# When the mask, constant and weight loads start, separate probability tiles, and another order of the same work in a fused attention and RWKV kernel

### Which function is being tuned?

```python
# x, ctx: (64, 64, 256)
q, k, v = x @ Wq + bq, ctx @ Wk + bk, ctx @ Wv + bv
attn = softmax(einsum("bkgld,bksd->bkgls", q, k) / sqrt(8) + mask, axis=-1)
out = einsum("bkgls,bksd->bkgld", attn, v) ... @ Wo + bo
x = layernorm(out + x) * gamma + beta                    # x0 in the kernel
xn = _ln(x, ln1_w, ln1_b);  sx = _token_shift(xn, state[:, i1])
xxx = tanh((xn + sx * maa_x) @ maa_w1)                   # five groups of 32
x5 = xn + sx * (maa_stack + xxx @ maa_w2)                # five mixes
w = exp(-exp(time_decay + tanh(x5[1] @ decay_w1) @ decay_w2))
r, k, v, g = x5[3] @ Wr.T, x5[0] @ Wk.T, x5[2] @ Wv.T, silu(x5[4] @ Wg.T)
def step(s, (r_t, k_t, v_t, w_t)):                       # 64 steps, state 8 x 8 a head
    a = k_t[:, :, :, None] * v_t[:, :, None, :]
    return a + w_t[:, :, :, None] * s, einsum("bhk,bhkd->bhd", r_t, u * a + s)
x = x + (groupnorm(outs) * gn_w + gn_b) * g @ Wo.T
xn2 = _ln(x, ln2_w, ln2_b);  sx2 = _token_shift(xn2, state[:, i0])
kk = square(relu((xn2 + sx2 * maa_k) @ Wk2.T));  rr = sigmoid((xn2 + sx2 * maa_r) @ Wr2.T)
x = x + rr * (kk @ Wv2.T)
```

### What does the change do?

Four things change. ScalarE loads its activation table first, waits until x of group 0 has landed, and then issues both masks and the first 128 columns of the constants. SyncE issues the weight load w1a ahead of x in tokens and of the broadcast rows. The probabilities of each group get one wide tile with a place for each of the 4 pairs, where two places took turns, and the maxima too; the wait of `masked` on the transposes of two pairs back is gone. The order of the calls of all four compute engines is another one: TensorE's is shown in full, the others as their first lines. The computation is the same.

```diff
--- before.py
+++ after.py
@@ -127,7 +127,7 @@
         for i in range(GROUPS):
 
             wide = arena(f"wide{i}",
-                         [("kbd", 2 * GROUP), ("q2", NB * P), ("prob0", 2 * GROUP), ("prob1", 2 * GROUP),
+                         [("kbd", 2 * GROUP), ("q2", NB * P), ("prob", 2 * NB * GROUP),
                           ("probT0", 2 * GROUP), ("probT1", 2 * GROUP)],
                          [("a", HS * CM), ("e", 2 * NB * (L + 1))])
 
@@ -141,7 +141,7 @@
                         [("sq2", CM), ("lnv2", CM), ("rstd2", CM), ("xhg", CM), ("ggb", CM), ("x2", CM),
                          ("xh2", CM), ("rr", CM), ("krelu", CM), ("res", CM), ("sx2", CM), ("xk", CM), ("xr", CM)])
             t = {**wide, **small, **mid}
-            t["mx"] = sb(f"mx{i}", 4 * KV)
+            t["mx"] = sb(f"mx{i}", 2 * NB * KV)
             t["mk"] = sb(f"mk{i}", NB * L)
             t["x0"] = sb(f"x0_{i}", CM)
             t["xb"] = sb(f"xb{i}", CM)
@@ -151,7 +151,6 @@
             t["row1"] = sb(f"row1_{i}", FIRST)
             t["restr"] = sb(f"restr{i}", REST)
             t["s0m"] = sb(f"s0m{i}", 4 * HS)
-            t["prob"] = [t["prob0"], t["prob1"]]
             t["probT"] = [t["probT0"], t["probT1"]]
             t["mix"] = [t["mix0"], t["mix1"], t["mix2"], t["mix3"], t["mix4"]]
...
@@ -209,10 +208,10 @@
 
         def scores(t, b, gp):
 
-            return t["prob"][b % 2][:, gp * GROUP:(gp + 1) * GROUP]
+            return t["prob"][:, (2 * b + gp) * GROUP:(2 * b + gp + 1) * GROUP]
 
         def maxima(t, b, gp):
-            n = 2 * (b % 2) + gp
+            n = 2 * b + gp
             return t["mx"][:, n * KV:(n + 1) * KV]
 
         def now(ap):
@@ -306,9 +305,9 @@
             load_w0(AT["wo"], AT["wo"] + W0_COLS["wo"], "wo_in")
             sp.dma_start(cst[:, P:CONST_COLS], consts[:, P:CONST_COLS]).then_inc(S["cst2_in"], 16)
             load_rows(0)
+            load_w1(0, AT["wr"], "w1a_in")
             load_xt(0)
             sp.dma_start(rowv_sb[:, :], rowv.broadcast_to([P, 3 * E])).then_inc(S["rows_in"], 16)
-            load_w1(0, AT["wr"], "w1a_in")
             load_rows(1)
             load_xt(1)
             load_w1(AT["wr"], AT["fv"] + W1_COLS["fv"], "w1b_in")
@@ -395,8 +394,8 @@
                 else:
                     pe.wait_ge(S["pt_ev"], n)
                 for p in range(4):
-                    at = gp * GROUP + p * P
-                    last = nc.tensor.transpose(T[i]["bank"][2][:, p * P:(p + 1) * P], T[i]["prob"][b % 2][:, at:at + P],
+                    last = nc.tensor.transpose(T[i]["bank"][2][:, p * P:(p + 1) * P],
+                                               scores(T[i], b, gp)[:, p * P:(p + 1) * P],
                                                C["ident"])
                 last.then_inc(S["tr_mm"], 1)
...
@@ -645,19 +644,19 @@
-            warm(0, 5); v_proj(0); k_proj(0); q_proj(0); qk(0, 0); k_proj(1); q_proj(1); tr(0, 0, 0); qk(0, 1)
-            tr(0, 0, 1); v_proj(1); tr(0, 1, 0); pv(0, 0); tr(0, 1, 1); centerw(0); tr(0, 2, 0); qk(1, 0)
-            tr(0, 2, 1); pv(0, 1); tr(0, 3, 0); pv(0, 2); tr(0, 3, 1); tr(1, 0, 0); qk(1, 1); pv(0, 3)
-            tr(1, 0, 1); wo(0, 0); wo(0, 1); tr(1, 1, 0); tr(1, 1, 1); pv(1, 0); tr(1, 2, 0); pv(1, 1)
-            tr1(0, 0); tr1(0, 1); tr(1, 2, 1); w1mm(0); tr(1, 3, 0); pv(1, 2); tr(1, 3, 1); w2mm(0, 0)
-            w2mm(0, 1); w2mm(0, 2); w2mm(0, 3); pv(1, 3); w2mm(0, 4); wo(1, 0); wo(1, 1); dec1(0); v1mm(0)
+            warm(0, 5); v_proj(0); k_proj(0); q_proj(0); qk(0, 0); q_proj(1); k_proj(1); tr(0, 0, 0); qk(0, 1)
+            v_proj(1); tr(0, 0, 1); pv(0, 0); tr(0, 1, 0); qk(1, 0); tr(0, 1, 1); centerw(0); tr(0, 2, 0)
+            pv(0, 1); tr(0, 2, 1); qk(1, 1); tr(0, 3, 0); pv(0, 2); tr(0, 3, 1); tr(1, 0, 0); pv(0, 3)
+            tr(1, 0, 1); wo(0, 0); wo(0, 1); tr(1, 1, 0); pv(1, 0); tr(1, 1, 1); tr(1, 2, 0); pv(1, 1)
+            tr(1, 2, 1); tr1(0, 0); tr1(0, 1); tr(1, 3, 0); w1mm(0); tr(1, 3, 1); pv(1, 2); w2mm(0, 0)
+            w2mm(0, 1); w2mm(0, 2); w2mm(0, 3); pv(1, 3); w2mm(0, 4); wo(1, 0); v1mm(0); dec1(0); wo(1, 1)
             k1mm(0); r1mm(0); dec2(0); vrep(0, 0); vrep(0, 1); tr1(1, 0); tr1(1, 1); gmm(0); w1mm(1); vrep(0, 2)
             w2mm(1, 0); w2mm(1, 1); w2mm(1, 2); w2mm(1, 3); rukmm(0); w2mm(1, 4); v1mm(1); dec1(1); vrep(0, 3)
-            k1mm(1); r1mm(1); vrep(1, 0); vrep(1, 1); dec2(1); gmm(1); acc(0, 0); vrep(1, 2); wob(0, 0)
-            acc(0, 1); wob(0, 1); varg(0, 0); vrep(1, 3); varg(0, 1); rukmm(1); wob(1, 0); wo1(0, 0); wo1(0, 1)
-            acc(1, 0); acc(1, 1); tr2(0, 0); varg(1, 0); wob(1, 1); tr2(0, 1); varg(1, 1); fkmm(0, 0); wo1(1, 0)
-            frmm(0, 0); wo1(1, 1); fvmm(0, 0); tr2(1, 0); fkmm(0, 1); frmm(0, 1); tr2(1, 1); fvmm(0, 1)
-            fkmm(1, 0); frmm(1, 0); fkmm(1, 1); fvmm(1, 0); frmm(1, 1); fvmm(1, 1)
+            k1mm(1); r1mm(1); dec2(1); vrep(1, 0); vrep(1, 1); gmm(1); acc(0, 0); vrep(1, 2); wob(0, 0)
+            rukmm(1); vrep(1, 3); acc(0, 1); varg(0, 0); wob(1, 1); wob(1, 0); wob(0, 1); wo1(0, 0); varg(0, 1)
+            acc(1, 0); acc(1, 1); varg(1, 0); tr2(0, 0); wo1(0, 1); varg(1, 1); wo1(1, 0); fkmm(0, 0); tr2(0, 1)
+            wo1(1, 1); frmm(0, 0); tr2(1, 0); fvmm(0, 0); fkmm(0, 1); frmm(0, 1); tr2(1, 1); fkmm(1, 0)
+            fvmm(0, 1); frmm(1, 0); fkmm(1, 1); frmm(1, 1); fvmm(1, 0); fvmm(1, 1)
...
@@ -693,8 +692,6 @@
                 if b == 0 and gp == 0:
                     dve.wait_ge(D["m_in"][i], 16)
                 dve.wait_ge(S["qk_mm"], n + 1)
-                if b >= 2:
-                    dve.wait_ge(S["tr_mm"], n - 3)
                 v.tensor_tensor(heads(scores(T[i], b, gp)), heads(score_bank(2 * (b % 2) + gp)[:, :]),
@@ -875,24 +872,24 @@
...
             v_ev(0); k_ev(0); kbdf(0, 0); masked(0, 0, 0); maxf(0, 0, 0); masked(0, 0, 1); masked(0, 1, 0)
-            maxf(0, 0, 1); masked(0, 1, 1); maxf(0, 1, 0); maxf(0, 1, 1); masked(0, 2, 0); maxf(0, 2, 0)
-            masked(0, 2, 1); k_ev(1); maxf(0, 2, 1); kbdf(1, 0); masked(0, 3, 0); masked(0, 3, 1); maxf(0, 3, 0)
...
+            masked(0, 1, 1); maxf(0, 0, 1); maxf(0, 1, 0); maxf(0, 1, 1); masked(0, 2, 0); masked(0, 2, 1)
+            k_ev(1); masked(0, 3, 0); kbdf(1, 0); masked(0, 3, 1); maxf(0, 2, 0); maxf(0, 2, 1); maxf(0, 3, 0)
...
@@ -1104,28 +1101,29 @@
 
 
             act.dma_start(w0_sb[:, 0:AT["wq"]], w0[:, 0:AT["wq"]]).then_inc(S["wk_in"], 16)
+            s.preload_act_table_set("natural_log_exp_and_others")
+            act.wait_ge(D["x_in"][0], 16)
             act.dma_start(T[0]["mk"][:, :], mask[0]).then_inc(D["m_in"][0], 16)
             act.dma_start(cst[:, 0:P], consts[:, 0:P]).then_inc(S["cst_in"], 16)
             act.dma_start(T[1]["mk"][:, :], mask[1]).then_inc(D["m_in"][1], 16)
 
-            s.preload_act_table_set("natural_log_exp_and_others")
             act.wait_ge(S["bqs"], 1)
             act.wait_ge(S["ready"], 1)
-            q_ev(0, 0); q_ev(0, 1); q_ev(0, 2); q_ev(0, 3); expo(0, 0, 0); q_ev(1, 0); q_ev(1, 1)
-            pt_ev(0, 0, 0); expo(0, 0, 1); q_ev(1, 2); q_ev(1, 3); expo(0, 1, 0); pt_ev(0, 0, 1); expo(0, 1, 1)
...
+            q_ev(0, 0); q_ev(0, 1); q_ev(0, 2); q_ev(0, 3); expo(0, 0, 0); q_ev(1, 0); pt_ev(0, 0, 0)
+            q_ev(1, 1); expo(0, 0, 1); q_ev(1, 2); expo(0, 1, 0); pt_ev(0, 0, 1); expo(0, 1, 1); q_ev(1, 3)
...
@@ -1270,14 +1268,14 @@
...
-            kbdg(0, 1); sub(0, 0, 0); row1f(0); s8uf(0); sub(0, 0, 1); sub(0, 1, 0); sub(0, 1, 1); sub(0, 2, 0)
-            sub(0, 2, 1); xbf(0); sub(0, 3, 0); sub(0, 3, 1); sub(1, 0, 0); kbdg(1, 1); sub(1, 0, 1)
...
+            kbdg(0, 1); sub(0, 0, 0); meanf(0); sub(0, 0, 1); sub(0, 1, 0); sub(0, 1, 1); kbdg(1, 1); row1f(0)
+            sub(0, 2, 0); sub(0, 2, 1); sub(0, 3, 0); sub(0, 3, 1); sub(1, 0, 0); sub(1, 0, 1); xbf(0)
...
```

More of the change, by code:

```diff
@@ L877, in _ @@
             v_ev(0); k_ev(0); kbdf(0, 0); masked(0, 0, 0); maxf(0, 0, 0); masked(0, 0, 1); masked(0, 1, 0)
-            maxf(0, 0, 1); masked(0, 1, 1); maxf(0, 1, 0); maxf(0, 1, 1); masked(0, 2, 0); maxf(0, 2, 0)
-            masked(0, 2, 1); k_ev(1); maxf(0, 2, 1); kbdf(1, 0); masked(0, 3, 0); masked(0, 3, 1); maxf(0, 3, 0)
-            maxf(0, 3, 1); v_ev(1); o_ev(0, 0); masked(1, 0, 0); maxf(1, 0, 0); masked(1, 0, 1); o_ev(0, 1)
-            masked(1, 1, 0); masked(1, 1, 1); maxf(1, 0, 1); maxf(1, 1, 0); o_ev(0, 2); maxf(1, 1, 1)
@@ new lines, in _ @@
+            maxf(0, 3, 1); masked(1, 0, 0); o_ev(0, 0); masked(1, 0, 1); masked(1, 1, 0); masked(1, 1, 1)
+            maxf(1, 0, 0); maxf(1, 0, 1); o_ev(0, 1); maxf(1, 1, 0); masked(1, 2, 0); maxf(1, 1, 1); v_ev(1)
+            o_ev(0, 2); maxf(1, 2, 0); masked(1, 2, 1); masked(1, 3, 0); masked(1, 3, 1); o_ev(0, 3)
+            maxf(1, 2, 1); maxf(1, 3, 0); residual0(0, 0); spread0(0, 0); residual0(0, 1); spread0(0, 1)
+            ugf(0, 0); ugf(0, 1); x0f(0, 0); o_ev(1, 0); spread1(0, 0); x0f(0, 1); spread1(0, 1); normal1(0, 0)
@@ new lines, in _ @@
```

(42 more changed lines are left out.)

### What does the profiler show before the change?

The page is one execution under the profiler, slowest core; times in us unless marked ns, Lnnn a source line. Parts: engine busy times, 40 slices in busy tenths (PEclk is TensorE's granted clock), DMA queues, the critical chain, the costliest instruction groups (busy, mean ns, idle before and its releaser), DMA issues.

```text
span 117.9 us, 2695 instructions; the slowest of 8 cores (115.0 to 117.9 us)
## 1 busy us (share of the span) xinstructions
PE 103.5 (88%) x1018; PEld 75.7 (64%) x1018; DVE 88.6 (75%) x175; ACT 71.0 (60%) x182; POOL 70.5 (60%) x81
## 2 busy tenths in 40 slices
PE   6967889688987879989999999979999997999990
PEld 5565667475855657667867787657354644888960
DVE  0023499957989985189927999999999997988632
ACT  1302149826978897994789686133713808849940
POOL 8004099883799935039951579999999920250070
PEclk9999999999999999999999999999999999999999
DMA  2999999940000000000000000000000000000022
GB/s 41 190 278 281 341 217 262 314 165 21 6 3 3 6 3 0 6 0 0 0 0 6 0 0 0 0 0 6 0 0 0 3 0 3 6 0 0 0 88 90
DMA packets 3469, 6.88 MB, mean 58 GB/s; under 512 B 896, under 2 KB 1920, under 8 KB 3200
## 3 DMA queue, kind: packets, MB, share of 16 engines
q1 hardware_dynamic: 2880, 6.17, 18.3%
q10 hardware_dynamic: 576, 0.54, 2.0%
HBM read 6.18 MB, written 0.52 MB: 57 GB/s over the span
## 4 chain that ended last, share of the span: by engine, by line
PE 53%; DMA 14%; DVE 12%; ACT 7%; issue 5%; SPq 5%; DVEq 0%; ACTq 0%
PE bank L323 48%; DMA w_sb<-w 14%; DVE wide L820 7%; PE bank L399 4%; ACT wide L918 1%; PE bank L438 1%; DVE wide L811 1%; ACT small L926 1%; DVE wide L825 1%; PE bank L611 1%; ACT small L928 1%; SPq L278 1%; DVE small L710 1%; SPq L286 1%; ACT wide L1067 1%
## 5 line engine op out<-in xcount | busy, mean ns | idle before, releaser
L323 PE MATMUL bank<-mid,w_sb 128*128 128x256 f32 (+3 forms) x160 | 27.2, 355 | 0.7 <-ACT mid L992 0.7
L323 PEld LDWEIGHTS bank<-mid,w_sb 128*128 128x128 f32 (+2 forms) x160 | 21.9, 183 | 5.9 <-issue 2.4
L1150 POOL TENSOR_TENSOR wide<-wide,mx 128x512 f32<-128x512 f32 x16 | 16.9, 1066 | 9.4 <-DVE mx L705 9.3
L1242 POOL TENSOR_TENSOR wide<-small,wide 128x1024 f32<-128x1024 f32 x7 | 16.7, 2401 | 3.8 <-DVE wide L820 3.8
L820 DVE TENSOR_TENSOR_SCAN wide<-bank,wide 128x512 f32<-128x512 f32 x16 | 18.4, 1204 | 0.3 <-ACT bank L1071 0.2
L323 PE MATMUL bank<-w_sb,mid 128*128 128x256 f32 x64 | 16.0, 388 | 0.0
L698 DVE TENSOR_TENSOR wide<-bank,mk 128x512 f32<-128x512 f32 x16 | 10.7, 684 | 5.1 <-PE bank L323 5.0
L323 PEld LDWEIGHTS bank<-w_sb,mid 128*128 128x128 f32 x64 | 11.3, 190 | 3.9 <-issue 1.8
L1260 POOL TENSOR_TENSOR mid<-mid,xn 128x512 f32<-128x512 f32 x8 | 9.8, 1225 | 6.2 <-DVE mid L787 5.9
L912 ACT ACTIVATE wide<-wide 128x512 f32<-128x512 f32 x16 | 10.0, 630 | 4.5 <-POOL wide L1150 4.5
L918 ACT COPY wide<-bank 128x512 f32<-128x512 f32 x16 | 9.2, 582 | 4.0 <-PE bank L399 3.9
(11 more groups left out here) (118 smaller groups left out, 195.9 us busy)
## 6 DMA issues: line engine op xcount, KB each, us to landing
w_sb<-w SPq DMA_DIRECT2D x1, 1536.0 KB, 18.4
w_sb<-w SPq DMA_DIRECT2D x1, 1120.0 KB, 16.9
small<-cT SPq DMA_DIRECT2D x2, 256.0 KB, 7.2
small<-xT SPq DMA_DIRECT2D x2, 256.0 KB, 8.3
w_sb<-w SPq DMA_DIRECT2D x2, 256.0 KB, 9.1
xb<-xtok SPq DMA_DIRECT2D x2, 256.0 KB, 12.6
out<-mid SPq DMA_DIRECT2D x4, 128.0 KB, 1.7
rowv_sb<-rowv SPq DMA_DIRECT2D x1, 384.0 KB, 13.1
```

The source lines that it names most:

```text
L323: return nc.tensor.matmul(out, lhsT, rhs, start=start, stop=stop, skip_group_check=True)
L1150: g.tensor_tensor(p, p, maxima(T[i], b, gp).unsqueeze(2).broadcast_to([P, KV, L]), ALU.subtract)\
L1242: g.tensor_tensor(a, for_both_columns(T[i]["r1"]), a, ALU.mult).then_inc(S["rsp"], 1)
```

### How fast was the old version?

| | before |
|---|---|
| time, median of 3 runs | 118.93 us (118.14 to 118.95) |
| time of the profiled execution | 119.69 us |
| its span on the slowest core (core 1) | 117.9 us |
| spans of the 8 cores | 115.0 to 117.9 us |
| busy: PE, DVE, ACT, POOL | 103.5, 88.6, 71.0, 70.5 us |
| HBM read | 6.18 MB |
| weight load w1a (L289, first) | 1120 KB, issued at 7.24 us |
| x of a group in tokens (L292), rows (L310) | 256 KB, 384 KB, issued at 5.96 and 6.44 us |
| x of group 0 (L278) | 256 KB, issued at 1.17 us, landed 7.0 us later |
| granted TensorE clock | full in all but core 3 (0.997) |

### What was expected?

DMA engines bound the stretch where loads change, then TensorE, and VectorE's scans from 79 to 97 us. 118.9 - 0.5 - 1.0 - 0.5 = 116.9, plus 0.3 for new waits: 117.2 us, 115.3 to 119.6 in 8 of 10 cases.

### Faster or slower?

New time over old: 1.059, so slower.

| | before | after |
|---|---|---|
| time, median of 6 runs each | 118.94 us (118.14 to 119.47) | 126.31 us (125.23 to 138.1) |
| ratio | 1 | 1.059, 95% interval 1.052 to 1.067 |
| time of the profiled execution | 119.69 us | 126.11 us |
| its span on the slowest core | 117.9 us (core 1) | 124.3 us (core 5) |
| spans of the 8 cores | 115.0 to 117.9 us | 116.8 to 124.3 us |

The kernel became 6% slower. The ratios here leave out executions in which one die as a whole was slower, at a lower clock, than the other, such as the one of 138.1 us; the two of the changed kernel that are kept took 126.11 and 125.94 us.

What follows compares the result with a forecast made beforehand.

Steps and rivals of the forecast that it cites:

- The late masks: Masks start near 8.2 us, once x has landed, and are wanted at 13.46 us; the sum counted no loss.
- strongest way to the other side: Masks again take 8.4 us, land at 16.7 us, softmax starts 3.2 us later: 120.6 us; slower by over 1% 0.19.
- The front: At the kernel's start, masks and constants leave the queue ahead of the first projections: 0.5 us gained, an estimate.
- The weight load, 1.0 us: This load lands about 2.3 us earlier, so PE's 1.64 us wait at 24.14 us goes: 1.0 us gained.
- The tiles and the order: Between 24 and 52 us PE idles 3.9 us; earlier masking and another interleaving may take 0.5 us of it.

### Why was the prediction wrong?

The forecast was 117.2 us; the change took 126.31 us, 5.9% more than before.

**The main cause.** On half of the cores of the profiled execution the mask of group 0 arrives too late. It is issued once x has landed, at 7.5 to 8.4 us there, with the 1120 KB weight load issued ahead of it and the DMA engines full. It takes 9.0 to 10.1 us, the softmax can't start before 16.5 to 18.4 us where it started at 12.3 to 13.6 us, and TensorE stands idle for 5.6 us and falls to half its clock. With the masks issued at once and all else as changed, the kernel took 1.0046 times (1.0007 to 1.0085) the time of before, not 1.059. With ScalarE's wait on x kept but SyncE's weight load, and x in tokens and the rows behind it, held back until 8.1 to 9.6 us, it took 1.0055 times (1.0001 to 1.0109). So the loss is not there when the masks are issued early, nor when they are issued late with these loads behind them. How much of the delay each of the three loads makes wasn't separated; that the weight load matters is seen on one core in two kernels, where the mask took 7.50 us when issued 0.27 us ahead of it and 10.00 us when issued 0.36 us behind it.

**Where the time is**, by three moments of one core each: the first masked tile, with which the softmax begins, the start of the first output projection, and the end of the span. "Hole filled" is the changed kernel with 12 matmuls on zeros on TensorE while it waits for the mask.

| kernel, core | first masked tile | to first output projection | from there to the end |
|---|---|---|---|
| before, core 1 | 13.46 us | 21.36 us | 83.1 us |
| before, core 0 | 12.34 us | 19.52 us | 83.1 us |
| before with the weight load moved, core 5 | 14.24 us | 19.53 us | 83.0 us |
| changed, masks at once, core 1 | 13.05 us | 20.69 us | 83.8 us |
| changed, hole filled, core 5 | 17.64 us | 20.69 us | 83.7 us |
| changed, core 5 | 18.42 us | 22.17 us | 83.7 us |

Between the slowest cores, 124.3 - 117.9 = 6.4 us: 5.0 us for the mask, 0.8 us in the middle, 0.6 us behind. The middle nets three things: 1.5 us for the clock (22.17 - 20.69), 1.2 us for the new tiles and order (20.69 - 19.53), and 1.8 us won since the wait for the weight load is gone (21.36 - 19.53).

**The late masks, the step that failed.** The forecast said that they start near 8.2 us, are wanted at 13.46 us, and that the 8.4 us from issue to landing belonged mostly to the first rush. So the sum had no term for them. That was wrong: with SyncE's loads issued ahead, the queue was more in the way at 8 us than at the start. The masks issued at 1.2 and 2.1 us took 7.2 to 9.6 us on core 1 before; on the changed kernel's core 5 they took 10.0 and 13.9 us, and for 3.6 us after the first issue no packet of their queue moved. The forecast had this as its strongest way to the other side and gave slower a chance of 0.19, with 120.6 us. It took the old 8.4 us and a start of 3.2 us later, where the mask took 10 us and the start was 5.0 us later, and it left out the clock: TensorE's granted clock fell from 1.00 to 0.50 in the idle stretch, and with that stretch filled by matmuls on zeros the way to the output projection was 1.5 to 2.0 us shorter. It also missed that the two moves of loads meet: late masks alone, in the kernel before, cost a ratio of 1.023 (1.012 to 1.034), as they took 8.0 to 8.8 us.

**The front, 0.5 us for the query projection: there, but it led to nothing.** The forecast counted 0.5 us since the masks no longer stand ahead of the weights. ScalarE starts to evacuate the first query projection at 9.7 us in the changed kernel and at 10.3 us with the masks at once (means of the 8 cores, one execution each), and at 9.5 against 10.2 us with and without late masks in the kernel before. But the first masked tile then waits for its mask. With the weight load held and the masks late it started at 12.07 to 14.00 us, with the masks at once at 12.25 to 14.50 us, and the two kernels' ratios are the same within their intervals.

**The weight load, 1.0 us: right in kind.** The wait of 1.5 to 2.1 us on three cores is gone in the changed kernel and with that move alone, for which the ratio is 0.995 (0.988 to 1.002), 0.6 us at the middle; from the times that is not shown apart from nothing. The forecast did not say what makes it small: the core that then ends last is another one.

**The tiles and the order, 0.5 us won: the traces show a loss.** They cost 1.2 us up to the first output projection and 0.6 us behind it, by the table. Over all cores the first way took 19.5 to 20.1 us with only the load moved and 20.7 us with the new tiles and order (21.5 on one core), so it is 0.6 us at least. The separate tiles let VectorE mask group 1 early, and the new order does so: three more masked tiles, 0.68 us each, stand ahead of the evacuation that group 0's output projection waits for, and VectorE is full on the way there (20.57 of 20.69 us, against 18.72 of 19.53 us with only the load moved). That this is the cause is read from the traces, not tested. The time of the whole points the same way, 1.0046 (1.0007 to 1.0085) with the moved load and the new order against 0.995 (0.988 to 1.002) with the moved load alone, but the intervals touch. What the tiles and what the order cost wasn't separated.

### What carries over to other kernels?

A small load that the first stage needs has to be issued before the large loads fill the queues: 128 KB issued at 8 us behind a megabyte took 10 us, and putting it off to help another load brought the projections forward by 0.6 us and the softmax by nothing. The order of issue decides, and two engines that issue by themselves can swap it: 0.3 us earlier or later was worth 2.5 us on one core. Ask of each load what stands issued ahead of it on all queues at that time, on the slowest core and not on the mean one. A hole that long on TensorE costs the wait and then the half clock too, 1.5 to 2.0 us here; and room to run ahead, as the separate tiles gave, can be a loss when a full engine uses it for work that isn't yet wanted.

### What did the runs show of the hardware?

- Another queue is no way past issued loads. In the changed kernel ScalarE's queue moved no packet from 8.4 to 12 us on core 5, with SyncE's queue taking all 16 DMA engines; with the large load issued behind the masks it moved nothing from 7.5 to 10 us either, but 0.16 MB between 11 and 12 us, on core 4. The Trainium skill ("DMA: Bandwidth & Descriptors", Queues, rings and completion order) says that a DMA engine takes turns between the queues that have work, a packet at a time. From 11 us the second trace looks like that; in the first more than 3.6 us passed from the issue to the queue's first packet. What sets that time, the size of the load's packets or what the engine has already taken in, wasn't tried.
- The cores don't get their data at one time. In the profiled execution of the changed kernel the first weights had landed by 4.3 to 5.1 us on the even cores and by 6.0 to 6.6 us on the odd ones, with the same instructions, and x of group 0, on which ScalarE waits, came in the same two groups. So the even cores issued their masks early (5.0 to 5.5 us) and the odd ones late (7.5 to 8.4 us), and ended at about 117 and at 123 to 124 us. It isn't the number of the core: in each of the seven profiled kernels one core of every pair 0/1, 2/3, 4/5 and 6/7 had its first weights 0.5 to 2.3 us ahead of the other, and which one differed. With late masks in the kernel before, the four late cores were 1, 2, 5 and 6, again one of each pair.
- Matmuls on zeros held the granted clock at 1.00 through a wait of 5 us. On the slow cores 1 and 5 the span was 1.8 and 2.3 us shorter with them; on core 0, whose mask came early, it was 3.1 us longer.
